# Layer norm after graph attention: epsilon's product per tile with its row sum read from PSUM, the variance's addition on GpSimd

## The chip, the cores and the metric

One core of one Trainium2 chip. The metric is the device time of one execution in microseconds. Engines: TensorE (PE), VectorE (DVE), ScalarE (ACT), GpSimd (POOL) and SyncE (SP), which issues the transfers here.

## The reference

x is (8, 1024, 128) float32: 8 graphs of 1024 nodes. adj is (8, 1024, 1024) int32; by construction of the inputs it holds 0 and 1 only.

```python
def _edge_scores(h, a_k):
    e = jnp.einsum('bid,bjd->bij', h * a_k[:, 0], h)
    return jax.nn.leaky_relu(e, negative_slope=0.2)
scores = jnp.where(adj == 1, _edge_scores(h, a_0), NEG_INF)   # kinds 2, 3, 4 likewise with a_1, a_2, a_3
alpha = jax.nn.softmax(scores, axis=-1)
out = jnp.einsum('bij,bjd->bid', alpha, h)
x = _layernorm(x + out, axis=-1)      # (v - mean) / sqrt(var + 1e-5)
```

## The kernel before

The 8 x 1024 rows are cut into G = 64 tiles of 128 rows, eight tiles (T = 8) to a graph, and the engines run in a software pipeline over the tiles g = 0 to 63, each with an instruction order written out by hand and semaphores between the engines. Only the kind adj == 1 is computed in the fast path; a count of "faults" at the end would send the kernel to a general path.

For tile g the work goes like this:

- TensorE, `edges(g)` (L475): six products of 512 columns into one of two PSUM buffers `ps_edge`. It waits for the merge of tile g - 2, which reads the same buffer (`scores_ready`).
- ScalarE, `slope(g)` (L511), the part of the leaky relu; GpSimd, `add_mask(g)` (L467), adds the mask to it; VectorE, `merge(g)` (L517), adds both to `neg_scores` and takes the row minimum. GpSimd also makes the masks (`make_mask`, L451).
- ScalarE, `exponentials(g)` (L530); TensorE, `transposes(g)` (L539), eight transposes of 128x128.
- ScalarE, `split_high(g)` (L553), and VectorE, `split_rest(g)` (L564): each transposed half becomes a float16 pair `pT_hi`, `pT_lo`.
- TensorE, `gather(g)` (L601): 24 products with `x_pair` into `ps_out` (for tiles 61 and 63 into `ps_prep`). Column 128 of it is the row sum of the exponentials.
- VectorE, `residual(g)` (L630), writes y = row sum * x + gathered row, and the row sum itself in column 128 (x_raw has a zero there); `statistics(g)` (L640) and `moments(g)` (L645) give mean and variance of this unnormalised y. Since y is scaled by the row sum s, the layer norm's epsilon must be scaled by s * s: `eps_parts` (L650) computes s * EPS * s, and `variances` (L657) adds it to the variance. Both run once for a quad of Q = 4 tiles.
- GpSimd, `inverse_std` (L664), variance to the power -0.5, and `shifts` (L670), -mean times that, once per quad; ScalarE, `normalise` (L678), writes the output tile; SyncE stores it.

TensorE's order in step g is: `prepare_transposes` for the next graph in two steps of every eight, `edges(g + 3)`, `transposes(g + 1)`, `gather(g)`. VectorE's order is: the preparation's parts in some steps, `split_rest(g)`, `residual(g - 1)`, `moments(g - 2)`, `statistics(g - 1)`, in every fourth step `eps_parts`, in the step after it `variances`, and `merge(g + 2)`. GpSimd's order is: in steps 2 and 3 of every four `inverse_std` and `shifts`, then `add_mask(g + 3)` and `make_mask(g + 5)`. `gather(g)` waits for `y_ready` of tile g - 1, as `ps_out` is written anew. The last three tiles have an order of their own behind the loop (L904 to L924).

Of the kernel before, what the change touches and what calls it, by code (L numbers as in the profile page):

```python
# [8 lines left out]
ALU = mybir.AluOpType  # L9
# [7 lines left out]
EPS = 1e-05  # L17
# [17 lines left out]
Q = 4  # L35
Y_SLOTS = 3 * Q
# [6 lines left out]
def gnn_layer(nc, x, adj, a_all, out):  # L43
    B, N, D = x.shape
# [5 lines left out]
    with ctx:  # L50
# [6 lines left out]
        def sem(name):  # L57
            return ctx.enter_context(nc.semaphore(name))
# [50 lines left out]
        G = B * T  # L109
        QUADS = G // Q  # L110
# [17 lines left out]
        y = sb("y", [P, Y_SLOTS, D + 4])  # L128
        stats = sb("stats", [P, Y_SLOTS, 6])
        mean_var = sb("mean_var", [P, Y_SLOTS, 2])  # L130
        eps_part = sb("eps_part", [P, Y_SLOTS])
# [3 lines left out]
        variance = sb("variance", [P, G])  # L135
# [49 lines left out]
        moments_ready = sem("moments_ready")  # L185
        eps_ready = sem("eps_ready")
        variance_ready = sem("variance_ready")
        std_ready = sem("std_ready")
        neg_mean_ready = sem("neg_mean_ready")
        shift_ready = sem("shift_ready")  # L190
# [406 lines left out]
        def gather_place(g):  # L597

            return ps_prep if g in (G - 3, G - 1) else ps_out

        def gather(pe, g):  # L601

            b = g // T
            if g % T == 0:
                if b == 0:
                    pe.wait_ge(x_split, 2)
                else:
                    pe.wait_ge(pair_landed[b % 2], 32 * ((b + 1) // 2))
            place = gather_place(g)
            if g < G - 2:  # L610
                pe.wait_ge(lo_ready, 2 * g + 2)
            if g >= G - 2:

                pe.wait_ge(y_ready, g - 1)
            elif g >= 1 and g != G - 3:

                pe.wait_ge(y_ready, g)
            for j in range(T):
                if g >= G - 2 and j % Q == 0:

                    pe.wait_ge(last_lo_ready, 2 * (g - G + 2) + j // Q + 1)
                pj = slice(j * P, (j + 1) * P)
                pe.matmul(place[:, 0:D + 1], pT_hi[:, g % 2, pj], x_pair[:, b % 2, j, D:2 * D + 1],  # L623
                          start=(j == 0), stop=False)
                pe.matmul(place[:, 0:D], pT_hi[:, g % 2, pj], x_pair[:, b % 2, j, 0:D], start=False, stop=False)  # L625
                last = pe.matmul(place[:, 0:D + 1], pT_lo[:, g % 2, pj], x_pair[:, b % 2, j, D:2 * D + 1],  # L626
                                 start=False, stop=(j == T - 1))
            last.then_inc(pv_ready, 1)

        def residual(dve, g):  # L630

            b, t = g // T, g % T
            if g >= Y_SLOTS:

                dve.wait_ge(out_ready, g // Q - 2)
            dve.wait_ge(pv_ready, g + 1)
            dve.scalar_tensor_tensor(y[:, g % Y_SLOTS, 0:D + 1], x_raw[:, b % X_SLOTS, t, :],  # L637
                                     gather_place(g)[:, D:D + 1], gather_place(g)[:, 0:D + 1], op0=ALU.mult, op1=ALU.add).then_inc(y_ready, 1)

        def statistics(dve, g):  # L640

            dve.wait_ge(y_ready, g + 1)
            dve.bn_stats(stats[:, g % Y_SLOTS, :], y[:, g % Y_SLOTS, 0:D]).then_inc(stats_ready, 1)  # L643
# [3 lines left out]
            dve.wait_ge(stats_ready, g + 1)  # L647
            dve.bn_aggr(mean_var[:, g % Y_SLOTS, :], stats[:, g % Y_SLOTS, :]).then_inc(moments_ready, 1)  # L648

        def eps_parts(dve, g, count):  # L650

            rows = slice(g % Y_SLOTS, g % Y_SLOTS + count)
            dve.wait_ge(y_ready, g + count)
            dve.scalar_tensor_tensor(eps_part[:, rows], y[:, rows, D], EPS, y[:, rows, D],
                                     op0=ALU.mult, op1=ALU.mult).then_inc(eps_ready, 1)

        def variances(dve, n, g, count):  # L657

            rows = slice(g % Y_SLOTS, g % Y_SLOTS + count)
            dve.wait_ge(moments_ready, g + count)  # L660
            dve.wait_ge(eps_ready, n + 1)
            dve.tensor_tensor(variance[:, g:g + count], mean_var[:, rows, 1], eps_part[:, rows], ALU.add).then_inc(variance_ready, 1)  # L662

        def inverse_std(pool, n, g, count):  # L664

            rows = slice(g % Y_SLOTS, g % Y_SLOTS + count)
            pool.wait_ge(variance_ready, n + 1)
            pool.tensor_tensor(std_inv[:, rows], variance[:, g:g + count], power[:, 0:count], ALU.pow).then_inc(std_ready, 1)  # L668

        def shifts(pool, n, g, count):  # L670
# [68 lines left out]
        @block.gpsimd  # L739
        def _(pool):  # L740
            pool.memset(ident[:, :], 0.0).then_inc(ident_zeroed, 1)
            pool.memset(power[:, :], -0.5)
            pool.memset(ones[:, :], 1.0)
            pool.wait_ge(ident_zeroed, 1)
            pool.affine_select(out=ident[:, :], in_=ident[:, :], compare_op=ALU.not_equal, fill=1.0, base=0,
                               pattern=[[-1, P]], channel_multiplier=1).then_inc(ident_ready, 1)
            pool.wait_ge(ident_ready, 1)
            pool.tensor_copy(ident_bf[:, :], ident[:, :]).then_inc(consts_ready, 1)
            pool.memset(x_pair[:, :, :, 2 * D:2 * D + 2], X_SCALE)
            pool.memset(x_raw[:, :, :, D:D + 1], 0.0)  # L750
            pool.memset(faults[:, 3 * G + 1:3 * G + 2], float(G)).then_inc(ones_ready, 1)
            scale_first_x(pool)
            make_first_mask(pool, 0)
            make_first_mask(pool, 1).then_inc(mask_ready, 1)
            make_mask(pool, 1)
            make_mask(pool, 2)
            for k in range(2):
                rest_first_x(pool, k)
            make_mask(pool, 3)
            make_mask(pool, 4)  # L760
            for g in range(G):
                if g % Q == 2 and g >= Q:
                    inverse_std(pool, g // Q - 1, g - Q - 2, Q)
                if g % Q == 3 and g >= Q:
                    shifts(pool, g // Q - 1, g - Q - 3, Q)
                if g + 3 < G - 1:
                    add_mask(pool, g + 3)
                if g + 5 < G:
                    make_mask(pool, g + 5)
            inverse_std(pool, QUADS - 1, G - Q, 2)  # L770
            shifts(pool, QUADS - 1, G - Q, 2)
            inverse_std(pool, QUADS, G - 2, 1)
            inverse_std(pool, QUADS + 1, G - 1, 1)

# [87 lines left out]
        def _(dve):  # L862
# [16 lines left out]
            for g in range(G):  # L879
                for h in range(2, 2 * B):  # L880
                    if g == prep_step(h) + 1:
                        prepare_rest(dve, h)
                    if g == prep_step(h) + 2:
                        prepare_scaled_rest(dve, h)
                if g < G - 2:
                    split_rest(dve, g)
                else:
                    for k in range(2):
                        last_rest(dve, g, k)
                if g in range(1, G - 1):  # L890
                    residual(dve, g - 1)
                if g >= 2:
                    moments(dve, g - 2)
                if g in range(1, G - 1):
                    statistics(dve, g - 1)
                if g % Q == 0 and g >= Q:
                    eps_parts(dve, g - Q, Q)
                if g % Q == 1 and g >= Q:
                    variances(dve, g // Q - 1, g - Q - 1, Q)
                if g + 2 < G - 1:  # L900
                    merge(dve, g + 2)
                if g + 3 == G - 1:
                    merge(dve, g + 3)
            eps_parts(dve, G - Q, 2)  # L904
            variances(dve, QUADS - 1, G - Q, 2)
            dve.tensor_scalar(faults[:, 3 * G:3 * G + 1], faults[:, 3 * G:3 * G + 1], A_LIMIT, None, ALU.is_ge)
            dve.tensor_scalar(faults[:, 0:G], row_min[:, :], MAX_LIMIT, None, ALU.is_ge)
            residual(dve, G - 2)
            statistics(dve, G - 2)
            eps_parts(dve, G - 2, 1)  # L910
            moments(dve, G - 2)
            variances(dve, QUADS, G - 2, 1)
            dve.tensor_scalar(faults[:, G:2 * G], row_min[:, :], -MAX_LIMIT, None, ALU.is_le)
            residual(dve, G - 1)
            statistics(dve, G - 1)
            eps_parts(dve, G - 1, 1)
            moments(dve, G - 1)
            variances(dve, QUADS + 1, G - 1, 1)
            normalise_last(dve, QUADS, G - 2)
            dve.wait_ge(variance_ready, QUADS + 2)  # L920
            dve.tensor_scalar(faults[:, 2 * G:3 * G], variance[:, :], VAR_LIMIT, -1.0, ALU.is_lt, ALU.mult).then_inc(faults_step, 1)
            normalise_last(dve, QUADS + 1, G - 1)
            dve.wait_ge(faults_step, 1)
# [25 lines left out]
```

## Time and profile before

| | us |
|---|---|
| median of 3 runs | 254.48 (254.41 to 256.03) |
| the profiled execution | 254.55 |
| its span | 252.8 |
| matmuls on TensorE, busy | 244.1 |
| ScalarE, busy | 236.1 |
| VectorE, busy | 230.2 |
| GpSimd, busy | 219.2 |

The span is the time from the first to the last instruction of the profiled execution; the time of an execution is somewhat longer. Rows of a timeline have the start in us from the span's start, the duration, engine, line of the kernel and operation, output and input with their shapes, and the count of instructions that are merged into the row; in brackets stands the engine's idle time ahead of it and what ended it. Rows of groups have a line, engine and operation, shapes and count, then busy us and mean ns of one, then idle us of the engine ahead of them. PEld is TensorE's weight load. The end of a matmul is modelled, and one instruction's row can overlap that of the next.

### The profile page before, as it was taken

What the parts mean: (1) busy time and instruction counts of PE and PEld (TensorE: products, weight loads), DVE (VectorE), ACT (ScalarE), POOL (GpSimd) and SP (SyncE); (2) the same over time, 40 slices, a digit from 0 to 9 for tenths busy, and PEclk for the clock granted to TensorE, in tenths of its full rate; (3) what the DMA queues carried; (4) which work ended last, traced back from release to release, by engine and by line L of the source; (5) the groups of instructions that cost most, each with busy time, mean ns of one, the idle gap of its engine ahead of it and who ended that gap; (6) DMA issues with size and microseconds to landing.
All of it is one profiled execution on the core that took longest, in us unless ns stands there. A gap on an engine that the chain in (4) does not pass through costs nothing.

```text
span 252.8 us, 6924 instructions
## 1 busy us (share of the span) xinstructions
PE 244.1 (97%) x2520; PEld 190.6 (75%) x2520; DVE 230.2 (91%) x528; ACT 236.1 (93%) x353; POOL 219.2 (87%) x190
## 2 busy tenths in 40 slices
PE   7899999999999999999999999999999999999982
PEld 3367887787788778778777877877787787778782
DVE  0669998999989999999989999899999999898986
ACT  3799988999999999999999999999999999999893
POOL 2849889899998999999898998989999898999723
PEclk9999999999999999999999999999999999999998
DMA  6999447946584955958378675957559454920104
GB/s 184 374 354 336 129 133 190 220 133 202 199 192 156 272 176 161 220 158 259 133 233 204 164 238 158 202 186 244 177 174 242 128 174 158 190 63 3 45 0 125
DMA packets 41713, 46.06 MB, mean 182 GB/s; under 512 B 16976, under 2 KB 33360, under 8 KB 41680
## 3 DMA queue, kind: packets, MB, share of 16 engines
q1 hardware_dynamic: 40864, 45.03, 62.4%
q10 hardware_dynamic: 816, 0.59, 0.7%
q8 instruction: 20, 0.33, 0.5%
q14 instruction: 13, 0.11, 0.1%
HBM read 37.75 MB, written 4.19 MB: 166 GB/s over the span
## 4 chain that ended last, share of the span: by engine, by line
PE 90%; ACT 3%; DVE 2%; DMA 2%; issue 1%; POOL 1%; POOLq 0%; SPq 0%; ACTq 0%; DVEq 0%
PE ps_edge L491 32%; PE ps_trans L549 22%; PE ps_out L626 11%; PE ps_out L623 11%; PE ps_out L625 11%; PE ps_prep L367 2%; DMA x_raw<-in_x 2%; DVE pT_lo L594 1%; ACT probs L536 1%; ACT sloped L514 1%; ACT pT_hi L561 1%; PE ps_out L780 1%; PE ps_edge L499 1%; DVE neg_scores L526 0%; POOL std_inv L668 0%
## 5 line engine op out<-in xcount | busy, mean ns | idle before, releaser
L472 POOL TENSOR_TENSOR sloped<-sloped,mask 128x1024 f32<-128x1024 f32 x60 | 128.0, 2134 | 15.4 <-ACT sloped L514 15.3
L491 PE MATMUL ps_edge<-hT 128*128 128x512 f16 x384 | 93.3, 379 | 0.8 <-DVE row_min L526 0.7
L623 PE MATMUL ps_out<-x_pair,pT_hi 128*128 128x129 f16 x496 | 87.1, 220 | 0.0
L626 PE MATMUL ps_out<-x_pair,pT_lo 128*128 128x129 f16 x496 | 87.1, 220 | 0.0
L625 PE MATMUL ps_out<-x_pair,pT_hi 128*128 128x128 f16 x496 | 87.0, 219 | 0.0
L569 DVE SCALAR_TENSOR_TENSOR pT_lo<-ps_trans,pT_hi 128x512 f16<-128x512 f32 x124 | 79.6, 683 | 7.8 <-ACT pT_hi L561 7.5
L526 DVE CUSTOM_DVE_ANT_0 neg_scores<-ps_edge,sloped 128x1024 f32<-128x1024 f32 x64 | 77.7, 1215 | 5.5 <-POOL sloped L472 3.4
L536 ACT ACTIVATE probs<-neg_scores,row_min 128x1024 f32<-128x1024 f32 x64 | 74.5, 1166 | 1.5
L514 ACT ACTIVATE sloped<-ps_edge 128x1024 f32<-128x1024 f32 x64 | 66.3, 1035 | 6.2 <-PE ps_edge L491 2.2
L549 PEld LDWEIGHTS ps_trans<-ident,probs 128*128 128x128 f32 x496 | 57.0, 141 | 16.3 <-ACT probs L536 7.0
L561 ACT ACTIVATE pT_hi<-ps_trans 128x512 f16<-128x512 f32 x124 | 68.0, 615 | 0.0
L460 POOL TENSOR_SCALAR mask<-adj_in 128x1024 bf16<-128x1024 int32 x63 | 65.8, 1045 | 0.8 <-DMA adj_in<-in_adj 0.7
L549 PE MATMUL ps_trans<-ident,probs 128*128 128x128 f32 x496 | 65.0, 274 | 0.6 <-ACT probs L536 0.5
L491 PEld LDWEIGHTS ps_edge<-hT 128*128 128x128 f16 x384 | 35.3, 98 | 33.3 <-issue 2.2
L625 PEld LDWEIGHTS ps_out<-x_pair,pT_hi 128*128 128x128 f16 x496 | 48.5, 98 | 0.7
L626 PEld LDWEIGHTS ps_out<-x_pair,pT_lo 128*128 128x128 f16 x496 | 48.5, 98 | 0.0
L623 PEld LDWEIGHTS ps_out<-x_pair,pT_hi 128*128 128x128 f16 x496 | 48.5, 98 | 0.0
L686 ACT ACTIVATE y_out<-y,shift,std_inv 128x128 f32<-128x128 f32 x62 | 30.7, 503 | 0.8 <-POOL shift L676 0.8
L668 POOL TENSOR_TENSOR std_inv<-variance,power 128x4 f32<-128x4 f32 (+2 forms) x18 | 17.2, 953 | 7.6 <-DVE variance L662 7.6
L637 DVE SCALAR_TENSOR_TENSOR y<-x_raw,ps_out 128x129 f32<-128x129 f32 x62 | 21.4, 345 | 0.0
L643 DVE BATCH_NORM_STATS2 stats<-y 128x6 f32<-128x128 f32 x64 | 18.8, 294 | 0.1
L648 DVE BATCH_NORM_AGGREGATE mean_var<-stats 128x2 f32<-128x6 f32 x64 | 11.1, 174 | 0.0
(65 smaller groups left out, 134.8 us busy)
## 6 DMA issues: line engine op xcount, KB each, us to landing
adj_in<-in_adj SPq DMA_DIRECT2D x63, 512.0 KB, 3.9
out<-y_out SPq DMA_DIRECT2D x15, 256.0 KB, 4.2
x_raw<-in_x SPq DMA_DIRECT2D x7, 512.0 KB, 5.4
x_raw<-in_x ACTq DMA_DIRECT2D x1, 256.0 KB, 3.6
x_raw<-in_x SPq DMA_DIRECT2D x1, 256.0 KB, 4.7
adj_in<-in_adj ACTq DMA_DIRECT2D x1, 256.0 KB, 4.5
adj_in<-in_adj SPq DMA_DIRECT2D x1, 256.0 KB, 5.8
x_pair<-hT SPq DMA_TRANSPOSE x14, 5.2
```

The source lines that it names most:

```text
L460: pool.tensor_scalar(mask[:, g % MASK_SLOTS, :], adj_in[:, g % ADJ_SLOTS, :], -1.0, NO_EDGE, ALU.add, ALU.mult).then_inc(mask_ready, 1)
L472: pool.tensor_tensor(sloped[:, g % 2, c:N], sloped[:, g % 2, c:N], mask[:, g % MASK_SLOTS, c:N], ALU.add).then_inc(masked_ready, 1)
L491: last = pe.matmul(z[:, c:c + BANK], hT[:, b % 2, kind, rows], hT[:, b % 2, m, c:c + BANK], start=start, stop=stop)
L514: act.activation(sloped[:, g % 2, :], ps_edge[:, g % 2, :], ACT.Relu, scale=(1.0 - SLOPE) / SLOPE).then_inc(sloped_ready, 1)
L526: dve.tensor_tensor_reduce(out=neg_scores[:, g % ROW_SLOTS, :], in0=ps_edge[:, g % 2, :], in1=sloped[:, g % 2, :], scale=-1.0 / E_SCALE, s ...
L536: act.activation(probs[:, g % ROW_SLOTS, :], neg_scores[:, g % ROW_SLOTS, :], ACT.Exp, bias=row_min[:, g:g + 1], scale=-1.0).then_inc(prob ...
L549: last = pe.transpose(ps_trans[:, j, :], probs[:, g % ROW_SLOTS, j * P:(j + 1) * P], ident[:, :])
L561: act.activation(pT_hi[:, g % 2, half], ps_trans[:, k * Q:(k + 1) * Q, :].rearrange("p t d -> p (t d)"), ACT.Copy, scale=P_SCALE).then_inc ...
L569: dve.scalar_tensor_tensor(pT_lo[:, g % 2, half], ps_trans[:, k * Q:(k + 1) * Q, :].rearrange("p t d -> p (t d)"), P_SCALE, pT_hi[:, g % 2 ...
L623: pe.matmul(place[:, 0:D + 1], pT_hi[:, g % 2, pj], x_pair[:, b % 2, j, D:2 * D + 1], start=(j == 0), stop=False)
L625: pe.matmul(place[:, 0:D], pT_hi[:, g % 2, pj], x_pair[:, b % 2, j, 0:D], start=False, stop=False)
L626: last = pe.matmul(place[:, 0:D + 1], pT_lo[:, g % 2, pj], x_pair[:, b % 2, j, D:2 * D + 1], start=False, stop=(j == T - 1))
```

## The change

Epsilon's product is made for each tile (g - 1 in step g, between the moments and the statistics), with the row sum of its second factor read from PSUM (`gather_place`) instead of from y. `gather` now waits for this product (`eps_ready`) instead of for the residual. The addition to the variance is issued by GpSimd in front of the power for the 15 full quads of the loop; the last three additions stay on VectorE with a semaphore of their own.

```diff
--- before.py
+++ after.py
@@ -185,6 +185,7 @@
         moments_ready = sem("moments_ready")
         eps_ready = sem("eps_ready")
         variance_ready = sem("variance_ready")
+        last_variance_ready = sem("last_variance_ready")
         std_ready = sem("std_ready")
         neg_mean_ready = sem("neg_mean_ready")
         shift_ready = sem("shift_ready")
@@ -611,10 +612,10 @@
                 pe.wait_ge(lo_ready, 2 * g + 2)
             if g >= G - 2:
 
-                pe.wait_ge(y_ready, g - 1)
+                pe.wait_ge(eps_ready, g - 1)
             elif g >= 1 and g != G - 3:
 
-                pe.wait_ge(y_ready, g)
+                pe.wait_ge(eps_ready, g)
             for j in range(T):
                 if g >= G - 2 and j % Q == 0:
 
@@ -647,24 +648,27 @@
             dve.wait_ge(stats_ready, g + 1)
             dve.bn_aggr(mean_var[:, g % Y_SLOTS, :], stats[:, g % Y_SLOTS, :]).then_inc(moments_ready, 1)
 
-        def eps_parts(dve, g, count):
+        def eps_parts(dve, g):
+
+            r = g % Y_SLOTS
+            dve.wait_ge(y_ready, g + 1)
+            dve.scalar_tensor_tensor(eps_part[:, r:r + 1], y[:, r, D:D + 1], EPS, gather_place(g)[:, D:D + 1],
+                                     op0=ALU.mult, op1=ALU.mult).then_inc(eps_ready, 1)
+
+        def variances(eng, g, count, signal):
 
             rows = slice(g % Y_SLOTS, g % Y_SLOTS + count)
-            dve.wait_ge(y_ready, g + count)
-            dve.scalar_tensor_tensor(eps_part[:, rows], y[:, rows, D], EPS, y[:, rows, D],
-                                     op0=ALU.mult, op1=ALU.mult).then_inc(eps_ready, 1)
-
-        def variances(dve, n, g, count):
+            eng.wait_ge(moments_ready, g + count)
+            eng.wait_ge(eps_ready, g + count)
+            eng.tensor_tensor(variance[:, g:g + count], mean_var[:, rows, 1], eps_part[:, rows], ALU.add).then_inc(signal, 1)
+
+        def inverse_std(pool, n, g, count):
 
             rows = slice(g % Y_SLOTS, g % Y_SLOTS + count)
-            dve.wait_ge(moments_ready, g + count)
-            dve.wait_ge(eps_ready, n + 1)
-            dve.tensor_tensor(variance[:, g:g + count], mean_var[:, rows, 1], eps_part[:, rows], ALU.add).then_inc(variance_ready, 1)
-
-        def inverse_std(pool, n, g, count):
-
-            rows = slice(g % Y_SLOTS, g % Y_SLOTS + count)
-            pool.wait_ge(variance_ready, n + 1)
+            if n < QUADS - 1:
+                pool.wait_ge(variance_ready, n + 1)
+            else:
+                pool.wait_ge(last_variance_ready, n - QUADS + 2)
             pool.tensor_tensor(std_inv[:, rows], variance[:, g:g + count], power[:, 0:count], ALU.pow).then_inc(std_ready, 1)
 
         def shifts(pool, n, g, count):
@@ -760,6 +764,7 @@
             make_mask(pool, 4)
             for g in range(G):
                 if g % Q == 2 and g >= Q:
+                    variances(pool, g - Q - 2, Q, variance_ready)
                     inverse_std(pool, g // Q - 1, g - Q - 2, Q)
                 if g % Q == 3 and g >= Q:
                     shifts(pool, g // Q - 1, g - Q - 3, Q)
@@ -892,32 +897,28 @@
                 if g >= 2:
                     moments(dve, g - 2)
                 if g in range(1, G - 1):
+                    eps_parts(dve, g - 1)
                     statistics(dve, g - 1)
-                if g % Q == 0 and g >= Q:
-                    eps_parts(dve, g - Q, Q)
-                if g % Q == 1 and g >= Q:
-                    variances(dve, g // Q - 1, g - Q - 1, Q)
                 if g + 2 < G - 1:
                     merge(dve, g + 2)
                 if g + 3 == G - 1:
                     merge(dve, g + 3)
-            eps_parts(dve, G - Q, 2)
-            variances(dve, QUADS - 1, G - Q, 2)
+            variances(dve, G - Q, 2, last_variance_ready)
             dve.tensor_scalar(faults[:, 3 * G:3 * G + 1], faults[:, 3 * G:3 * G + 1], A_LIMIT, None, ALU.is_ge)
             dve.tensor_scalar(faults[:, 0:G], row_min[:, :], MAX_LIMIT, None, ALU.is_ge)
             residual(dve, G - 2)
+            eps_parts(dve, G - 2)
             statistics(dve, G - 2)
-            eps_parts(dve, G - 2, 1)
             moments(dve, G - 2)
-            variances(dve, QUADS, G - 2, 1)
+            variances(dve, G - 2, 1, last_variance_ready)
             dve.tensor_scalar(faults[:, G:2 * G], row_min[:, :], -MAX_LIMIT, None, ALU.is_le)
             residual(dve, G - 1)
             statistics(dve, G - 1)
-            eps_parts(dve, G - 1, 1)
+            eps_parts(dve, G - 1)
             moments(dve, G - 1)
-            variances(dve, QUADS + 1, G - 1, 1)
+            variances(dve, G - 1, 1, last_variance_ready)
             normalise_last(dve, QUADS, G - 2)
-            dve.wait_ge(variance_ready, QUADS + 2)
+            dve.wait_ge(last_variance_ready, 3)
             dve.tensor_scalar(faults[:, 2 * G:3 * G], variance[:, :], VAR_LIMIT, -1.0, ALU.is_lt, ALU.mult).then_inc(faults_step, 1)
             normalise_last(dve, QUADS + 1, G - 1)
             dve.wait_ge(faults_step, 1)
```

## Rows read from the trace of the kernel before

**Rows 1.** From the page: the chain that ended last, shares of the span by engine.

```profile
PE 90%; ACT 3%; DVE 2%; DMA 2%; issue 1%; POOL 1%; POOLq 0%; SPq 0%; ACTq 0%; DVEq 0%
```

**Rows 2.** Busy time by stretch: PE, PEld, DVE, ACT, POOL, clock, DMA.

```profile
93.65:123.29 29.64, 29.63 (x312) 23.47 (x313) 28.53 (x65) 29.17 (x45) 27.76 (x23) 1.00 0.73 196
```

**Rows 3.** Chain in order of time: start us, us, what.

```profile
91.20 1.09 PE ps_trans L549 x8
...
93.65 1.46 PE ps_edge L491 x6
...
98.63 0.87 PE ps_trans L549 x8
...
101.30 1.29 PE ps_edge L491 x6
...
109.64 1.06 PE ps_trans L549 x8
```

**Rows 4.** Timeline of VectorE, 90 to 94 us.

```profile
90.86 0.34 DVE L637 SCALAR_TENSOR_TENSOR y<-x_raw,ps_out 128x129 f32<-128x129 f32 x1
...
91.45 0.91 DVE L654 SCALAR_TENSOR_TENSOR eps_part<-y 128x4 f32<-128x4 f32 x1
...
92.28 1.21 DVE L526 CUSTOM_DVE_ANT_0 neg_scores<-ps_edge,sloped 128x1024 f32<-128x1024 f32 x1
```

**Rows 5.** Timeline of ScalarE, 102 to 110 us.

```profile
102.63 1.03 ACT L514 ACTIVATE sloped<-ps_edge 128x1024 f32<-128x1024 f32 x1
...
108.36 1.19 ACT L536 ACTIVATE probs<-neg_scores,row_min 128x1024 f32<-128x1024 f32 x1
```

**Rows 6.** Groups by line and shape; last two: one line each, with min/median/max ns.

```profile
L654 DVE SCALAR_TENSOR_TENSOR eps_part<-y 128x4 f32<-128x4 f32 x15 | 8.4, 560 | 0.0
...
L662 DVE TENSOR_TENSOR variance<-mean_var,eps_part 128x4 f32<-128x4 f32 x15 | 9.3, 622 | 0.0
...
L668 POOL TENSOR_TENSOR std_inv<-variance,power 128x4 f32<-128x4 f32 x15 | 15.3, 1019 | 4.3 <-DVE variance L662 4.3
...
L676 POOL TENSOR_TENSOR shift<-neg_mean,std_inv 128x4 f32<-128x4 f32 x15 | 3.0, 199 | 2.2
...
L926 DVE CAST fault_flag<-ps_out 1x1 int32<-1x1 f32 x1 | 0.1, 145 | 0.3 <-PE ps_out L806 0.3
...
L654 DVE SCALAR_TENSOR_TENSOR eps_part<-y x18: 130/362/914, 32.2 to 249.0; 128x4 f32<-128x4 f32 x15, 128x1 f32<-128x1 f32 x2, 128x2 f32<-128x2 f32 x1
...
L637 DVE SCALAR_TENSOR_TENSOR y<-x_raw,ps_out x62: 339/346/350, 20.6 to 247.3; 128x129 f32<-128x129 f32 x62
```

**Rows 7.** Timeline of GpSimd, 100 to 105 us.

```profile
100.35 2.13 POOL L472 TENSOR_TENSOR sloped<-sloped,mask 128x1024 f32<-128x1024 f32 x1
...
103.47 0.19 POOL L673 TENSOR_SCALAR neg_mean<-mean_var 128x4 f32<-128x4 f32 x1
...
103.80 0.20 POOL L676 TENSOR_TENSOR shift<-neg_mean,std_inv 128x4 f32<-128x4 f32 x1
```

**Rows 8.** Timeline of VectorE, 102 to 108 us.

```profile
102.52 1.23 DVE L526 CUSTOM_DVE_ANT_0 neg_scores<-ps_edge,sloped 128x1024 f32<-128x1024 f32 x1 [0.43 <-POOL sloped L472]
...
106.06 0.15 DVE L654 SCALAR_TENSOR_TENSOR eps_part<-y 128x4 f32<-128x4 f32 x1
...
106.12 1.22 DVE L526 CUSTOM_DVE_ANT_0 neg_scores<-ps_edge,sloped 128x1024 f32<-128x1024 f32 x1
```

**Rows 9.** Timelines of TensorE's weight loads and of VectorE, 108 to 111 us.

```profile
108.12 1.02 PEld L491 LDWEIGHTS ps_edge<-hT 128*128 128x128 f16 x6
...
109.27 0.35 DVE L637 SCALAR_TENSOR_TENSOR y<-x_raw,ps_out 128x129 f32<-128x129 f32 x1
...
110.43 0.10 PEld L623 LDWEIGHTS ps_out<-x_pair,pT_hi 128*128 128x128 f16 x1
```

**Rows 10.** Timeline of VectorE at the end.

```profile
246.85 0.13 DVE L654 SCALAR_TENSOR_TENSOR eps_part<-y 128x2 f32<-128x2 f32 x1
...
247.92 0.14 DVE L654 SCALAR_TENSOR_TENSOR eps_part<-y 128x1 f32<-128x1 f32 x1
```

## The prediction

> **What bounds the kernel now.** I read first, on the page, the chain of work that ended last: TensorE makes up 90% of it [rows 1]. So what counts is what TensorE waits for; time saved elsewhere is worth nothing unless it ends such a wait. The table by stretch shows a pattern that repeats: eight tiles (one graph of the batch) take 29.64 us, with TensorE busy for 29.63, ScalarE 29.17, VectorE 28.53 and GpSimd 27.76, at the full granted clock [rows 2]. All four run close to full, so a delay of one can reach another.
>
> A TensorE that is always "busy" can still lose time, because a late operand drains its pipeline. The chain in order of time shows it: a normal group of six edge products takes 1.29 us and a normal group of eight transposes 0.87, but in each stretch one group of products takes 1.46 and two groups of transposes take 1.06 and 1.09 [rows 3]. Along the whole chain I counted 6 slow groups of products (one every 29.64 us, from 64.01 to 212.22) and 12 slow groups of transposes (from 50.35 to 209.77). They cost 6 x 0.17 = 1.0 us and 6 x (0.19 + 0.22) = 2.5 us. These 3.5 us are all that the middle of the kernel can give back.
>
> **Who is late there.** The products at 93.65 write the buffer that an earlier merge reads, so they wait for it. VectorE's timeline has epsilon's product at 91.45 with 0.91 us for 128x4 elements, and the merge (L526) behind it from 92.28 to 93.49, just ahead of the slow group [rows 4]. The slow transposes at 109.64 wait for exponentials: ScalarE's slope starts at 102.63, right as TensorE's products end (101.30 + 1.29 = 102.59), and from there ScalarE has no idle time until the exponentials at 108.36 end at 109.55 [rows 3, 5]. That lateness is ScalarE's own queue behind an anchor on TensorE, not VectorE's.
>
> **Why 0.91 us for four elements.** The product L654 spreads from 130 to 914 ns. It reads two tensors from SBUF, as the variance's addition L662 does (622 ns on average). L637 and the other readers of one SBUF and one PSUM tensor hardly spread: 339 to 350 ns over 62 instances, whatever GpSimd does [rows 6]. I read this as a read of two SBUF tensors that waits for the end of GpSimd's running addition, which takes 2.13 us [rows 7].
>
> **The change, part by part.**
>
> Removed from VectorE in the loop: 15 products of 560 ns and 15 additions of 622 ns, 17.7 us [rows 6], two of each per stretch: 2 x 1.18 = 2.4 us.
>
> Added to VectorE: a product of one element per tile, with one input in SBUF and one in PSUM. That form has no row. From below it is bounded by the undisturbed SBUF product, whose successor starts 0.06 us after it (106.06 to 106.12), from above by the 129-element residual of L637, 0.35 us [rows 4, 8]. It is nearest to the small ones; the only one-element read of PSUM, the flag's copy, takes 145 ns [rows 6]. I take 0.10 start to start, 0.8 us per stretch. VectorE gains 2.4 - 0.8 = 1.6 us per stretch.
>
> One rule speaks against that value: the Trainium skill (VectorE: DVE Perf Modes, "The TRN2 errata") gives a VectorE instruction 58 fixed cycles with its source in SBUF and 120 in PSUM, at 0.96 GHz an estimate of 0.065 us more per product. By it the three products that lie open in the tail would cost 0.2 us more, and the sum would be 253.8 instead of 253.6. The flag's copy of 145 ns from PSUM against the small SBUF products' 130 bears out little of it [rows 6].
>
> The slow products: in the tile at 90.86 the order becomes residual, moments, new product (+0.38, when y is written), statistics (+0.48), merge (+0.69). The merge starts at about 91.6 instead of 92.28 and ends at 92.8, where TensorE wants it by 93.3 or so [rows 3, 4]. The wait is gone with 0.5 us to spare: -1.0 us over six stretches. Next in line on TensorE are the slow transposes, which this does not move.
>
> Added to GpSimd: one 128x4 addition per quad in front of the power. The nearest row is the 128x4 product L676, 199 ns; with a semaphore between two such instructions, as from neg_mean at 103.47 to shift at 103.80, it is 0.33 us start to start. The upper bound is the power itself, 1019 ns [rows 6, 7]. It is the same cheap form as L676: I take 0.33, 0.7 us per stretch, against 1.9 us that GpSimd has idle [rows 2]. Where does it surface? Behind the power stands add_mask at 100.35, and VectorE's merge at 102.52 already idles 0.43 us for that [rows 7, 8]. With 0.33 more, the merge, the preparation and the two pT_lo halves behind it start 0.33 later, and the merge at 106.12 starts at about 106.5 and ends at 107.7; TensorE's products, whose weights load at 108.12, wait for it [rows 8, 9]. Cost 0, with 0.25 us of cover; its exponentials (108.36) are not held either [rows 5].
>
> Moved in TensorE's queue: gather waits for the new product instead of the residual, and behind it stand the next tile's products. The product is done 0.38 + 0.15 = 0.53 us after the residual starts, instead of 0.35. In the tightest place the residual starts at 109.27, with the delay above at 109.6, so the product is done at 110.1; the gather's weights load at 110.43 [rows 9]. Cost 0, with 0.3 us of cover; uncovered, about 0.2 us per stretch (a drained group as in rows 3).
>
> The tail, where VectorE runs back to back: one product (tile 61) comes in, +0.1. The two-tile product of 0.13 us in front of the two-tile addition goes, about -0.1. Tile 62's product (247.92) filled the time in which the moments wait for the statistics; it now stands ahead of them, in the open: +0.1 [rows 10]. Sum +0.1. SP's queue and its transfers keep their order and their waits.
>
> **Sum.** 252.8 - 1.0 + 0.1 = 251.9 us of span. The profiled execution took 254.55 us, 1.75 more than its span, which gives 253.65; it lies 0.07 above the median 254.48, so I predict 253.6 us, 0.3% less. About 1% is what a measurement of this kernel can tell from no change.
>
> **Rivals.**
>
> 1. The slow transposes go too. For it: the merges ahead of them come earlier, and the exponentials miss by little. Against it: ScalarE's run [rows 5] hangs on TensorE. If all twelve go: 253.6 - 2.5 = 251.1 us. Chance 0.12.
>
> 2. The wait only changes its place: TensorE drains once per stretch at another group (the products behind 108.12, or a gather at the new product). For it: cover of 0.25 and 0.3 us only [rows 9]. It gives the 1.0 back: 254.6 us. Chance 0.16.
>
> 3. The other side: the GpSimd addition costs as much as the power, 1.02 us. GpSimd's 27.76 becomes 29.8 per stretch against the 29.47 forecast: by load alone +0.33 on 7 stretches, 255.9 us. By lateness each of the 14 quads exceeds the cover by 1.02 - 0.33 - 0.25 = 0.44: +6.2, 259.8 us. I take the middle, 258 us. It decides from 0.6 us per addition on. Against it: L676 has 199 ns [rows 6]. Chance 0.06. The Trainium skill (GPSIMD Engine Reference, "Elementwise — side-by-side cycle accounting") holds elementwise work to belong on VectorE, GpSimd taking 1.96 times as long on 2048 elements; on four, the 199 ns show no such factor over VectorE's 130 to 145.
>
> 4. The change doesn't do what it says: the new product waits for GpSimd like the old one. Each tile then pays 560 - 80 ns of overlap = 0.48 us, 3.8 per stretch in place of 0.8. VectorE comes to 28.5 - 2.4 + 3.8 = 29.9 us, 0.5 above the forecast stretch, on 7 stretches +3.5: 257.1 us. Against it: L637's 339 to 350 ns. Chance 0.04. The Trainium skill (SBUF — State Buffer, "Who interferes with whom") has it that a VectorE instruction with at most one SBUF input doesn't contend with GpSimd; the trace agrees, with that spread of 11 ns.
>
> **How the numbers follow.** The forecast has 0.60 (its own range: 252.6 to 254.4), the rivals 0.12, 0.16, 0.06 and 0.04; 0.02 is left for anything else. The range takes in the forecast and rivals 1 and 2, with 0.4 beyond rival 2 for a tail that is dearer: 251.0 to 255.0. It leaves out 0.12. Faster by over 1% (under 251.9): rival 1 and 0.01 of the rest, 0.13. Slower by over 1% (over 257.0): rivals 3 and 4, 0.10. Within 1%: 0.77.
>
> **What the profile after would show.** Right: a stretch of eight tiles near 29.47 us; no product group of 1.46 in the chain, but still transposes of 1.06 to 1.09; 64 new products in a narrow group near 145 ns; the 128x4 addition on GpSimd near 200; the merge behind the power idle for up to 0.8 us. Wrong: products with a wide spread (rival 4), an addition of 500 ns or more (rival 3), a slow group in a new place (rival 2), no slow transposes (rival 1).

## The result and the profile after

| | before | changed |
|---|---|---|
| median of 22 runs each, us | 255.3 | 253.57 |
| lowest of them, us | 254.38 | 253.27 |

The ratio is 0.9953 with a 95% interval of [0.9933, 0.9974]: 0.5% faster, or 1.0 to 1.2 us. The runs of each kernel fall into two groups some 1.8 us apart, with 11 of the 22 before and 7 of the 22 after in the longer one, so the medians in the table differ by 1.7 us while like groups differ by 1.0 to 1.1. The profiled execution of the changed kernel has a span of 253.6 us, longer than the 252.8 before: its seven warm-up products took 2.99 us instead of 1.51 and the transposes and products around them were slower too, so everything behind them stands some 2 us later. The granted clock reads 1.00 there in both traces, so the rows don't say why. The stretches behind that place can be compared all the same.

Busy time by stretch, changed kernel; columns as in [rows 2]:

```profile
95.45:124.87 29.42, 29.42 (x313) 23.48 (x312) 27.09 (x70) 28.98 (x45) 28.08 (x25) 1.00 0.72 197
```

Eight tiles now take 29.42 us instead of 29.64. VectorE lost 1.4 us of busy time, ScalarE 0.2 and GpSimd gained 0.3.

The chain in order of time, same stretch as [rows 3], about 1.8 us later:

```profile
93.04 1.06 PE ps_trans L550 x8
...
95.45 1.29 PE ps_edge L492 x6
...
111.28 1.05 PE ps_trans L550 x8
...
227.21 1.33 PE ps_edge L492 x6
...
237.81 1.34 PE ps_edge L492 x6
```

The group of products behind a quad's last tile (95.45) takes 1.29 us, where it took 1.46 at 93.65. The slow transposes are still there, 12 of them, but now at 1.05 or 1.06 instead of 1.06 and 1.09. At 227.21 and 237.81, behind the last preparation, two product groups take 1.33 and 1.34: a small new lateness.

The changed instructions as groups by line and shape:

```profile
L655 DVE SCALAR_TENSOR_TENSOR eps_part<-y,ps_out 128x1 f32<-128x1 f32 x62 | 9.6, 155 | 0.1
...
L663 POOL TENSOR_TENSOR variance<-mean_var,eps_part 128x4 f32<-128x4 f32 x15 | 3.0, 202 | 4.0 <-DVE mean_var L649 4.0
...
L672 POOL TENSOR_TENSOR std_inv<-variance,power 128x4 f32<-128x4 f32 x15 | 15.3, 1019 | 1.2
```

And the product's spread (min/median/max ns), to be set beside the one of 130 to 914 in [rows 6]:

```profile
L655 DVE SCALAR_TENSOR_TENSOR eps_part<-y,ps_out x62: 155/155/158, 23.1 to 248.5; 128x1 f32<-128x1 f32 x62
```

VectorE's timeline in the tile that answers to [rows 4]:

```profile
92.70 0.35 DVE L638 SCALAR_TENSOR_TENSOR y<-x_raw,ps_out 128x129 f32<-128x129 f32 x1
...
93.08 0.15 DVE L655 SCALAR_TENSOR_TENSOR eps_part<-y,ps_out 128x1 f32<-128x1 f32 x1
...
93.15 0.28 DVE L644 BATCH_NORM_STATS2 stats<-y 128x6 f32<-128x128 f32 x1
...
93.36 1.21 DVE L527 CUSTOM_DVE_ANT_0 neg_scores<-ps_edge,sloped 128x1024 f32<-128x1024 f32 x1
```

The merge starts 0.66 us after the residual; before it was 92.28 - 90.86 = 1.42.

GpSimd's timeline at the power, as in [rows 7]; the addition stands at 101.00 and costs 0.28 us start to start:

```profile
101.00 0.20 POOL L663 TENSOR_TENSOR variance<-mean_var,eps_part 128x4 f32<-128x4 f32 x1
...
101.28 1.02 POOL L672 TENSOR_TENSOR std_inv<-variance,power 128x4 f32<-128x4 f32 x1
...
102.27 2.13 POOL L473 TENSOR_TENSOR sloped<-sloped,mask 128x1024 f32<-128x1024 f32 x1
...
105.38 0.18 POOL L677 TENSOR_SCALAR neg_mean<-mean_var 128x4 f32<-128x4 f32 x1
...
105.87 2.13 POOL L473 TENSOR_TENSOR sloped<-sloped,mask 128x1024 f32<-128x1024 f32 x1
```

And the merge that waits for it, as in [rows 8]; its idle time went from 0.43 to 0.64 us:

```profile
104.44 1.23 DVE L527 CUSTOM_DVE_ANT_0 neg_scores<-ps_edge,sloped 128x1024 f32<-128x1024 f32 x1 [0.64 <-POOL sloped L473]
```

### The profile page after: what moved, and what is told of

Its sections match the earlier page's. It is cut to its first block, busy times and chain, and to the rows that moved or that the text cites. A ratio compares the mean times of both kernels' runs of the same rounds, so it can differ in the third digit from the quotient of the medians.

```text
span 253.6 us, 6969 instructions
## 1 busy us (share of the span) xinstructions
PE 245.0 (97%) x2519; PEld 191.5 (76%) x2520; DVE 220.1 (87%) x559; ACT 234.9 (93%) x353; POOL 221.8 (87%) x205
## 4 chain that ended last, share of the span: by engine, by line
PE 90%; ACT 3%; DVE 2%; DMA 2%; issue 1%; POOL 1%; POOLq 0%; SPq 0%; ACTq 0%
PE ps_edge L492 32%; PE ps_trans L550 22%; PE ps_out L627 11%; PE ps_out L624 11%; PE ps_out L626 11%; PE ps_prep L368 2%; DMA x_raw<-in_x 2%; PE ps_out L785 1%; ACT probs L537 1%; DVE pT_lo L595 1%; ACT sloped L515 1%; ACT pT_hi L562 1%; PE ps_edge L500 1%; POOL std_inv L672 0%; DVE neg_scores L527 0%
## 5 line engine op out<-in xcount | busy, mean ns | idle before, releaser
L690 ACT ACTIVATE y_out<-y,shift,std_inv 128x128 f32<-128x128 f32 x62 | 31.3, 513 | 0.8 <-POOL shift L680 0.8
```

## The experiments

Ratios are against the kernel before, run on the same chip in the same job. The diffs are against the changed kernel unless the text says otherwise, and are shortened to the lines that matter.

**One half: the product alone.** The addition goes back to VectorE.

```diff
@@ gpsimd loop
-                    variances(pool, g - Q - 2, Q, variance_ready)
@@ vector loop, before the merge
+                if g % Q == 1 and g >= Q:
+                    variances(dve, g - Q - 1, Q, variance_ready)
```

> Epsilon's product per tile with its factor from PSUM, as in the changed kernel, but the variance's addition stays on VectorE in the loop, as before. My theory: the slow group of edge products came from the four-element product of two SBUF tensors alone, so it is gone here too: no product group of 1.46 us in the chain, a stretch of eight tiles of 29.42 to 29.47 us (29.64 before, 29.42 changed), ratio to before 0.996. The additions still spread up to about 930 ns, in a place where nothing on TensorE waits for them. Rival: the gain needs the addition's move, and the stretch stays above 29.55 us.

Ratio 0.9958 [0.9934, 0.9981], a stretch of 29.46 us (from one slow group of transposes to that eight tiles later, 92.60 to 122.06). No product group of the loop is slow any more. From the chain of this run:

```profile
92.60 1.09 PE ps_trans L550 x8
...
110.87 1.06 PE ps_trans L550 x8
```

So the product brings 0.18 of the 0.22 us per stretch. The rest is seen in the transposes: they have 1.06 and 1.09 here as before, 1.05 in the changed kernel. The timelines show how the addition reaches them. In this run it stands in front of a merge, the exponentials wait for that merge, and they start 1.27 us after the split ahead of them (pT_hi):

```profile
81.68 0.86 DVE L663 TENSOR_TENSOR variance<-mean_var,eps_part 128x4 f32<-128x4 f32 x1
...
82.45 1.13 ACT L562 ACTIVATE pT_hi<-ps_trans 128x512 f16<-128x512 f32 x2
...
83.72 1.15 ACT L537 ACTIVATE probs<-neg_scores,row_min 128x1024 f32<-128x1024 f32 x1
```

In the changed kernel it is 0.95 us:

```profile
82.90 1.13 ACT L562 ACTIVATE pT_hi<-ps_trans 128x512 f16<-128x512 f32 x2
83.85 1.21 ACT L537 ACTIVATE probs<-neg_scores,row_min 128x1024 f32<-128x1024 f32 x1
```

In the kernel before it is 1.25 us, and 0.96 in the run below, where the addition has left VectorE too. ScalarE has next to no idle time from there on, and of these 0.3 us some 0.03 to 0.04 are left at the exponentials that the slow transposes wait for: they start 2.28 us behind the start of the transposes ahead of them here and before, 2.24 and 2.25 us in the other two.

**The other half: the move alone.** Here the product is as in the kernel before and the addition on GpSimd.

```diff
@@ gather
-                pe.wait_ge(eps_ready, g)
+                pe.wait_ge(y_ready, g)
@@ vector loop
-                    eps_parts(dve, g - 1)
+                if g % Q == 0 and g >= Q:
+                    eps_parts(dve, g - Q, Q)
@@ eps_parts(dve, g, count), rows = the quad's
-            dve.scalar_tensor_tensor(eps_part[:, r:r + 1], y[:, r, D:D + 1], EPS, gather_place(g)[:, D:D + 1],
+            dve.scalar_tensor_tensor(eps_part[:, rows], y[:, rows, D], EPS, y[:, rows, D],
```

> The other half alone: the addition runs on GpSimd in front of the power, epsilon's product stays as before, once per quad from two SBUF tensors. My theory: the slow product group of 1.46 us stays, the stretch is 29.60 to 29.64 us, the ratio to before 0.998 to 1.001. Rival: the move is what brought the gain, stretch near 29.45 us. Third possibility, that GpSimd's 0.3 us more per quad costs something by itself: stretch above 29.7 us.

Ratio 1.0035 [1.0004, 1.0066], a stretch of 29.71 us: slower than before, though VectorE has one addition less. The timelines of VectorE and of GpSimd in this run show why:

```profile
91.59 1.00 DVE L655 SCALAR_TENSOR_TENSOR eps_part<-y 128x4 f32<-128x4 f32 x1
...
92.52 1.21 DVE L527 CUSTOM_DVE_ANT_0 neg_scores<-ps_edge,sloped 128x1024 f32<-128x1024 f32 x1
```

```profile
91.53 1.06 POOL L461 TENSOR_SCALAR mask<-adj_in 128x1024 bf16<-128x1024 int32 x1
```

GpSimd starts to make this mask at 91.53 and ends at 92.59; epsilon's product starts at 91.59 and ends at 92.59. In the kernel before, the product ran from 91.45 to 92.36 [rows 4], beside this mask, which ends at 92.34:

```profile
91.31 1.03 POOL L460 TENSOR_SCALAR mask<-adj_in 128x1024 bf16<-128x1024 int32 x1
```

So the product ends when GpSimd's instruction does, to 0.02 us. This holds, to 0.03 us, for every long product and addition of the loop in both traces. The product that starts in the same 0.01 us as a mask takes 0.15 us (106.06 in [rows 8]). Counted from the start of the slow transposes (91.20 and 91.34), the mask ends 0.11 us later here than before: about the added 0.28 us less 0.16 that GpSimd had idle. The chain has the wait at the same place as before:

```profile
91.34 1.06 PE ps_trans L550 x8
...
93.89 1.46 PE ps_edge L492 x6
```

From these transposes to the slow products it takes 2.55 us, where it took 93.65 - 91.20 = 2.45 before. The third possibility came true, just: its bound was 29.7 us. GpSimd's extra time is passed on through the blocked product.

**Both factors from SBUF.** One operand changes:

```diff
-            dve.scalar_tensor_tensor(eps_part[:, r:r + 1], y[:, r, D:D + 1], EPS, gather_place(g)[:, D:D + 1],
+            dve.scalar_tensor_tensor(eps_part[:, r:r + 1], y[:, r, D:D + 1], EPS, y[:, r, D:D + 1],
```

> The changed kernel, with both factors of each tile's product read from y in SBUF. Theory (a read of two SBUF tensors waits for GpSimd's running instruction): the 64 products spread from about 130 to over 900 ns with a mean of 400 to 600, VectorE has 2.6 to 4 us more per stretch, and the stretch grows by 0.3 to 2 us over 29.42: 255.5 to 268 us. Rival (it was the four elements or their stride that cost, not the ports): every product stays under 200 ns and the time is that of the changed kernel, about 253.5 us.

Ratio 1.0082 [1.0048, 1.0117], 256.8 us, a stretch of 30.02 us with VectorE busy for 29.84 of it:

```profile
83.17:113.19 30.02, 29.80 (x315) 23.36 (x313) 29.84 (x70) 29.37 (x45) 27.80 (x25) 1.00 0.69 192
```

```profile
L655 DVE SCALAR_TENSOR_TENSOR eps_part<-y x64: 141/451/1040, 21.0 to 251.3; 128x1 f32<-128x1 f32 x64
```

One element instead of four, and still up to 1040 ns, 470 on average. Shape and stride are out; what counts is that both tensors are read from SBUF while GpSimd runs. The long ones again end with GpSimd's instruction, some with the mask and some with add_mask's addition. Where GpSimd is idle, the same product is short:

```profile
247.66 0.16 DVE L655 SCALAR_TENSOR_TENSOR eps_part<-y 128x1 f32<-128x1 f32 x1
```

The chain shows where it now hurts, at gather's new wait, three times per stretch:

```profile
92.17 0.95 PE ps_trans L550 x8
...
93.12 0.12 issue
...
93.23 0.22 PE ps_out L624
```

**Take ScalarE's lateness away.** In the 12 steps that prepare the next graph from tile 7 on, VectorE writes the output tile.

```diff
@@ scalar loop
-                if g >= Q + 3:
+                if g >= Q + 3 and not on_dve(g):      # on_dve: g is a preparation step
@@ vector loop, before the merge
+                if on_dve(g):
+                    normalise_middle(dve, g)
@@ normalise_middle, s = g - Q - 3, r = s % Y_SLOTS
+            dve.wait_ge(std_ready, s // Q + 1)
+            dve.tensor_scalar(y_out[:, k, s % Q, :], y[:, r, 0:D], mean_var[:, r, 0:1], std_inv[:, r:r + 1],
+                              ALU.subtract, ALU.mult).then_inc(dve_out_ready, 1)
```

SyncE's stores and the reuse of y wait for `dve_out_ready` too.

> The changed kernel, with the output tile's normalisation of the steps in which the next graph is prepared (12 of 62) moved from ScalarE to VectorE, ahead of the merge. Theory: the slow transposes (12 groups of 1.05 us instead of 0.87) are set by ScalarE's queue behind TensorE's products, 0.39 us shorter here, so most of them vanish: -0.18 x 12 = -2.2 us, a stretch of 29.06 us and a time of 251.3 us, ratio to before 0.987. Rival (the slow transposes hang on VectorE's merges or on GpSimd): they stay, or move, stretch 29.3 to 29.5 us, no faster than the changed kernel.

Ratio 0.9881 [0.9843, 0.9919], 251.6 us. The stretch is 29.06 us, and no slow group is left between 20 and 220 us:

```profile
83.65:112.71 29.06, 29.06 (x314) 23.63 (x313) 28.23 (x72) 28.50 (x43) 28.04 (x25) 1.00 0.74 199
```

ScalarE has 28.50 us of busy time instead of 28.98, VectorE 28.23 instead of 27.09. So VectorE took work and TensorE still got faster: the slow transposes were ScalarE's, but for the small part seen above.

The moved instruction shows something more. It has one tensor and two factors per row as inputs, all in SBUF, and takes 712 to 931 ns in the loop against 346 in the tail:

```profile
L714 DVE TENSOR_SCALAR y_out<-y,mean_var,std_inv x12: 712/792/931, 44.8 to 201.1; 128x128 f32<-128x128 f32 x12
L723 DVE TENSOR_SCALAR y_out<-y,mean_var,std_inv x2: 345/346/346, 248.0 to 248.8; 128x128 f32<-128x128 f32 x2
```

```profile
113.73 1.05 POOL L464 TENSOR_SCALAR mask<-adj_in 128x1024 bf16<-128x1024 int32 x1
```

```profile
113.92 0.93 DVE L714 TENSOR_SCALAR y_out<-y,mean_var,std_inv 128x128 f32<-128x128 f32 x1
```

All 12 end 0.07 to 0.09 us behind the end of the instruction that GpSimd ran when they started (here 114.85 and 114.78). So two full tensors from SBUF aren't the only form that is held up beside GpSimd; which of its inputs does it here wasn't isolated.

**One more addition on GpSimd, and three more.** They go in front of the real one.

```diff
+                    for _ in range(1):                # 3 in the second run
+                        extra_addition(pool, g - Q - 2, Q)
                     variances(pool, g - Q - 2, Q, variance_ready)
```

> The changed kernel with one more 128x4 addition per quad on GpSimd in front of the variance's (its result is not used), each with a semaphore before the next. It measures the cover behind the addition. The prediction gave 0.25 us of cover behind the one addition; the changed kernel's trace has the addition at 101.00 and the power at 101.28, so one more costs 0.28 to 0.35 us. Theory A (cover 0.25 as predicted): just used up, a stretch of eight tiles of 29.42 to 29.6 us. Theory B (cover more like 0.4 to 0.5 us, read from the changed kernel, where the exponentials behind the merge that waits for GpSimd start 0.5 us after it ends): stretch 29.42 us, nothing moves on TensorE.

The stretch is 29.42 us, so the loop's cover is at least 0.28 us beyond the real addition. But the run is not free (ratio 1.0 [0.9967, 1.0032]). Its chain behind the last preparation:

```profile
223.80 1.46 PE ps_edge L495 x6
...
227.48 1.38 PE ps_edge L495 x6
...
238.28 1.46 PE ps_edge L495 x6
```

From the slow transposes at 210.74 to the end of the flag's copy it takes 0.6 us more than in the changed kernel. In these tiles TensorE has no preparation to do and needs 3.52 us per tile (1.29 + 0.87 and the gather), in the changed kernel's timeline GpSimd needs 105.38 - 102.27 = 3.11 us per tile for add_mask and the next mask, and per quad 1.27 (addition and power) + 0.49 (neg_mean and shift, 105.38 to 105.87): 3.11 + 1.76 / 4 = 3.55 us per tile. Without the addition it is 3.48, with one more 3.62. So in this stage the change itself makes GpSimd the slowest engine by a hair; where graphs are prepared, TensorE's mean is 3.68 and there is room. Neither theory had looked at this stage.

> The same with three more additions, 0.85 to 1.05 us per quad: about what rival 3 assumed (an addition as dear as the power). Both theories have the cover used up, by 0.4 to 0.7 us in each quad: GpSimd's 28.1 us of busy time goes to about 29.8, stretch at least 29.8 us, up to 30.8, time 256 to 263 us. If the stretch stays under 29.5 us, rival 3 would have been harmless in any case.

Ratio 1.0162 [1.0104, 1.022], 259.3 us (two runs only), stretch 30.11 us. The products wait again, for merges that wait for GpSimd:

```profile
90.92:121.03 30.11, 29.75 (x313) 23.34 (x314) 27.01 (x69) 29.41 (x46) 29.19 (x31) 1.00 0.71 193
```

```profile
90.92 1.46 PE ps_edge L495 x6
...
92.38 0.97 PE ps_trans L553 x8
```

```profile
DVE neg_scores L530 <- POOL sloped L476: 19.0, 16, 1.6
```

VectorE's merges idle for 19.0 us behind GpSimd, against 7.4 in the changed kernel. The cover in the loop lies between 0.28 and 0.84 us beyond the real addition. The sum by tile from above fits here too: 3.11 + (1.76 + 0.84) / 4 = 3.76 us per tile, 30.1 per stretch, though GpSimd's busy time is only 29.19. By the same sum, GpSimd reaches TensorE's 3.68 us per tile at about 0.5 us beyond the real addition, an estimate.

**The kernel before, with ScalarE's lateness taken away.** The diff of the normalisations, applied to the kernel before.

> The kernel before, with only the 12 output tiles' normalisation moved from ScalarE to VectorE (as in the run on the changed kernel that took the slow transposes away). Theory: the two causes are separate. The slow transposes go, the slow product group behind epsilon's product of two SBUF tensors stays: stretch 29.06 + 0.17 = 29.23 us, or somewhat more as VectorE has 0.26 us more in each of two tiles; time 252.3 us. Rival: with ScalarE's lateness gone the other lateness has cover too, stretch 29.06 us, and the change under study is then worth nothing in that kernel.

Ratio 0.9904 [0.9877, 0.993], 252.5 us, stretch 29.29 us. The two are separate but for the small part above: no slow transposes, and one slow product group per stretch:

```profile
94.43 1.46 PE ps_edge L494 x6
```

Beside the changed kernel with the same edit (29.06) the change is worth 0.23 us per stretch here, as it is 29.64 - 29.42 = 0.22 without it.

**The best version.** The changed kernel with the 12 normalisations, and the three fault comparisons (L907, L908, L914) moved in front of the last two tiles' pT_lo.

> The changed kernel with the 12 normalisations on VectorE, and with the three fault comparisons of the tail (L908, L909, L915) moved to where VectorE idles before the last two tiles' pT_lo. Theory: stretch 29.06 us, and the tail, in which VectorE runs back to back, 0.25 us shorter (three instructions with starts 0.07 to 0.1 us apart): 251.1 to 251.3 us, ratio to before 0.987. Rival: the tail hangs on GpSimd's powers, and nothing is gained by the move.

Ratio 0.9883 [0.9838, 0.9927], median 252.89 us of six runs, lowest 251.01 us against 251.29 without the tail's edit. In the traces the last six-product group (235.74 here, 235.60 there) is followed by the end 14.13 and 14.28 us later: 0.15 us saved, less than the 0.25 expected and not seen in the ratio (0.9881 without the edit).

**More products per tile.** Two and five more of the same form, in front of the one that gather waits for.

```diff
             dve.wait_ge(y_ready, g + 1)
+            for i in range(2):                        # 5 in the second run
+                dve.scalar_tensor_tensor(spare[:, 2 * g + i:2 * g + i + 1], y[:, r, D:D + 1], EPS,
+                                         gather_place(g)[:, D:D + 1], op0=ALU.mult, op1=ALU.mult)
```

> The changed kernel with two more one-element products per tile in front of the one that gather waits for, each with one input in SBUF and one in PSUM (their results are not used). It measures the product's price start to start and the cover of gather's new wait. In the changed kernel's trace the next instruction starts 0.07 to 0.08 us after such a product, so VectorE gets 8 x 0.15 = 1.2 us more per stretch of its 2.3 us of idle time, and gather's operand comes 0.15 us later, under the predicted cover of 0.3 us: stretch 29.42 us, nothing moves. If the product really costs the 0.1 us of the prediction or more, VectorE gets 1.6 us or more; still 29.42 us. If gather's wait had no cover, the stretch would be 0.2 us or more longer.

```profile
109.71 0.22 DVE L657 SCALAR_TENSOR_TENSOR spare<-y,ps_out 128x1 f32<-128x1 f32 x2
...
109.85 0.15 DVE L659 SCALAR_TENSOR_TENSOR eps_part<-y,ps_out 128x1 f32<-128x1 f32 x1
...
109.91 0.29 DVE L645 BATCH_NORM_STATS2 stats<-y 128x6 f32<-128x128 f32 x1
```

Two products from 109.71, the real one at 109.85, the statistics at 109.91: 0.07 us each. The stretch is 29.43 us; the time's ratio of 0.9978 [0.9939, 1.0017] doesn't tell it from the changed kernel nor from the one before.

> The same with five more products per tile: 0.35 to 0.4 us per tile, 2.8 to 3.2 us per stretch, more than the 2.3 us that VectorE has idle. Theory: VectorE becomes the bound or gather's wait loses its cover, stretch 29.6 to 30.3 us, time 254.5 to 260 us. If the stretch stays at 29.42 us, VectorE has more room than its busy time says and even a product six times as dear would have cost nothing.

Ratio 1.0084 [1.0046, 1.0122], stretch 29.63 us, at the low end of what was expected. A price six times as high costs the loop 0.21 us per stretch, nearly the whole gain, and 0.9 us in the tail, where VectorE runs back to back. VectorE is not the bound of the loop (29.22 us busy); gather's wait has lost its cover once per stretch, and the product behind it takes 0.22 us of the chain, where others take 0.06:

```profile
81.55 0.04 issue
81.59 0.22 PE ps_out L625
```

## Why the prediction was right, and where it was off

- **What the kernel waits for.** Right. One slow product group per stretch, from epsilon's product; it went with the product alone (the first run) and stayed with the move alone (the second).
- **Why four elements took 0.91 us.** The kind of cause was right: two reads from SBUF against a running instruction of GpSimd, shown by the run with one operand changed. The instruction was named wrongly. The text had "GpSimd's running addition, which takes 2.13 us"; at the slow group it is the mask that is being made (1.03 us before, 1.06 in the run of the move alone), whose end is the product's end. The 2.13 us addition holds up such products elsewhere, as at 224.10 before.
- **The new product.** Predicted 0.10 us start to start, measured 0.07 to 0.08. A factor in PSUM costs nothing extra here: behind the moments the product takes 155 ns with it, and 158 in the same place with both factors in SBUF and GpSimd idle (247.66 in the run of two SBUF factors). The Trainium skill (VectorE: DVE Perf Modes, "The TRN2 errata") has 62 cycles more with the source in PSUM, by my estimate 65 ns. The trace doesn't agree for this instruction.
- **The gain.** Predicted 29.47 us per stretch, measured 29.42. The term that was mis-sized is the one for the slow transposes, "which this does not move". They went from 1.06 and 1.09 to 1.05. The product alone leaves them at 1.06 and 1.09, the move alone has 1.06 and 1.06, so the shorter ones come with the addition leaving VectorE (0.84 us start to start at worst, in front of a merge, as at 109.86 before). It is 0.04 to 0.05 us per stretch, some 0.3 us in all, and takes the total from the predicted 0.9 to 1.1 or 1.2. The prediction had this lateness as "ScalarE's own queue" and "not VectorE's": a small part of it did come from VectorE, as the late exponentials of the first run show. The forecast of 253.6 us and the median of 253.57 lie closer than this miss allows, which is luck: the lowest runs lie 1.1 us apart, where 0.9 was forecast.
- **The addition on GpSimd.** Predicted 199 ns and 0.33 us start to start, measured 202 ns and 0.28. "Cost 0" was right in the loop. The prediction's limit was 0.33 + 0.25 = 0.58 us per quad; two additions, 0.56, are covered, and four, 1.12, aren't, so the 0.25 us was not put to a sharp test. It was not looked at where no graph is prepared. There GpSimd has no room, and the two groups of 1.33 and 1.34 us (0.04 and 0.05 above normal) are the part of it that the changed kernel pays; the product alone has neither of them, the move alone has both, at 1.34 and 1.35.
- **Gather's new wait.** Cost 0 in the changed kernel; two products more are still covered, five are not in one tile of eight, and a product blocked by GpSimd is not.
- **The tail.** Predicted +0.1 us; from the last six-product group to the end it takes 14.23 us before and 14.30 after, +0.07, of which 0.05 is the slow group itself.
- **Rivals.** Rival 1 didn't happen by this change; the run with the normalisations shows that it takes ScalarE to make it, and its 251.1 us became 251.6. Rival 2 happened by 0.1 us, behind the last preparation. Rival 3 was priced at 258 us for 0.69 us more than forecast; 0.84 more gave 259.3. Its lower price, 255.9 us by load, went by GpSimd's busy time; by starts, as in the sum per tile above, GpSimd is fuller than that. Rival 4 was priced at 257.1 us with 0.48 us per tile; the run with two SBUF factors gave 256.8 with 470 ns.

## What to carry to other kernels

A small VectorE instruction with two inputs in SBUF isn't small next to a busy GpSimd, and the moved normalisation wasn't either: compare the longest with the shortest instance before trusting a mean, and if one factor still lies in PSUM, read it there. Where all engines are within a few per cent of the bound, ask for each wait which engine sets its time; here two kinds of lateness of about the same size had different owners, and each needed its own edit. Check the cover of a moved instruction in every stage of the pipeline, also in the one where the bounding engine has less to do.

## What the runs showed that was not expected

- The move of the addition alone made the kernel slower (1.0035 [1.0004, 1.0066]): 0.28 us more on GpSimd delayed the end of its mask, and with it a VectorE product that merely overlapped it and waits for no semaphore of it. The two halves of the change are worth more together than apart: 29.71 and 29.46 us apart, 29.42 together, from 29.64.
- A late operand costs TensorE up to 0.22 us per group even where the chain shows no gap ahead of it: products took 1.46 instead of 1.29 us, and transposes 1.05 to 1.09 instead of 0.87.
- The normalisation moved to VectorE took 837 ns on average beside GpSimd and 346 in the tail, and the stretch was still 0.36 us shorter than in the changed kernel.
- One-element VectorE products follow one another every 0.07 us, though the row of each shows 155 ns.
